# Dense work of pass 1 placed by a plan, features loaded four groups ahead, attention scores summed as head rows

## The diff under test

Pass 1: `attr` has four buffers in place of two, and a feature load is issued four groups ahead. Counts, dense matmuls and their additions are laid out by `plan_dense`, which gives the steps from 10 to 145 about the same total of assumed costs (radial groups 1.3, a count 1.0, a dense matmul 0.16); before, each block had 9 steps of counts and then 15 of dense matmuls, with the last block's additions behind the loop. Additions now go four to a step, beginning one step after their block's last matmul.

Pass 2: the scores of a group are one matmul of a 112-column strip of weights (`a_rows`, in which the columns of the group's place hold `alpha_dot` and the others zeros) with the 512 edges of `act_a` as moving data, summed in PSUM over the superblock's 14 groups. Before, four tiles of `act_a` were loaded as weights against 8 columns, copied from PSUM to SBUF once in a superblock and transposed by four matmuls. The bank of the rows alternates between 4 and 7.

```diff
-            attr = sbuf("attr", [P, 2, P], f32, st)
+            attr = sbuf("attr", [P, 4, P], f32, st)
...
+        def plan_dense():
+            items, adds = ([[] for _ in range(S1)] for _ in range(2))
+            work = [w for b in range(DB) for w in [(COUNT_COST, "count", b * BT + i) for i in range(BT)]
+                    + [(PIECE_COST, "sum", (b, i)) for i in range(PIECES)]]
+            steps = range(OFF1, S1 - END1)
+            mlp = [len(radial_groups(n)) * MLP_COST for n in range(S1)]
+            level = (sum(cost for cost, _, _ in work) + sum(mlp[n] for n in steps)) / len(steps)
+            n, left = OFF1, level - mlp[OFF1]
+            for cost, kind, item in work:
+                while left < cost / 2 and n < S1 - END1 - 1:
+                    n += 1
+                    left += level - mlp[n]
+                items[n].append((kind, item))
+                left -= cost
+                if kind == "sum" and item[1] == PIECES - 1:
+                    for i in range(BT):
+                        adds[min(n + 1 + i // ADDS, S1 - 1)].append(item[0] * BT + i)
+            return items, adds
...
+            for j in range(4):
+                load_attr(j, j)
             for j in range(2):
-                load_attr(j, j)
                 load_ea(j, j)
-            with sp.Fori(0, NG // 2 - 1) as q:
-                for j in range(2):
-                    sp.wait_ge(s_l1, q * 2 + (j + 1))
-                    load_attr(q * 2 + (j + 2), j)
-                    store1(q * 2 + j, j)
-                    load_ea(q * 2 + (j + 2), j)
+            with sp.Fori(0, NG // 4 - 1) as q:
+                for j in range(4):
+                    sp.wait_ge(s_l1, q * 4 + (j + 1))
+                    load_attr(q * 4 + (j + 4), j)
+                    store1(q * 4 + j, j % 2)
+                    load_ea(q * 4 + (j + 2), j % 2)
...
-            def score_of(g, k, j):
+            def score_of(g, k, j, odd):
                 pe.wait_ge(s_u, g + 1)
-                for t in range(TPG):
-                    last = mm(ps[:, 4, ds(k * (TPG * H) + t * H, H)], act_a[:, j, t * P:t * P + P], a_dot[:],
-                              start=True, stop=True)
-                last.then_inc(s_sc, 1)
+                mm(ps[0:GPS * H, score_bank(odd), :], a_rows[:, (GPS - 1 - k) * H:(2 * GPS - 1 - k) * H], act_a[:, j, :],
+                   start=k == 0, stop=k == GPS - 1).then_inc(s_sc, 1)
...
-                if sm == 1:
-                    pe.wait_ge(s_sccopy, b)
-                    for t in range(TPG):
-                        last = nc.tensor.transpose(ps[0:GPS * H, 7, t * P:t * P + P], scores[:, t, :], ident[:])
-                    last.then_inc(s_turn, 1)
...
             radial(NG - 1)
-            for t in range(added, DT):
-                add_dense(t, S1)
...
-                dve.wait_ge(s_turn, b + 1)
-                turned = ps[0:GPS * H, 7, :]
+                dve.wait_ge(s_sc, b * GPS + GPS)
+                turned = ps[0:GPS * H, score_bank(odd), :]
...
-                if sm == 1:
-                    dve.wait_ge(s_sc, b * GPS)
-                    V.tensor_copy(scores[:].rearrange("p t (g h) -> p g t h", g=GPS),
-                                  ps[:, 4, 0:GPS * TPG * H].rearrange("p (g t h) -> p g t h", g=GPS, t=TPG)).then_inc(s_sccopy, 1)
```

More of the change, by code:

```diff
@@ L57 @@
 PIECES = 3 * NB
-OFF1, COUNT_STEPS, SUM_STEPS = 10, 9, 15
-assert DG * TPG == DT and OFF1 + DB * (COUNT_STEPS + SUM_STEPS) <= S1 and BT * SPAN <= 512
+OFF1, END1 = 10, 8
+MLP_COST, COUNT_COST, PIECE_COST, ADDS = 1.3, 1.0, 0.16, 4
+assert DG * TPG == DT and BT * SPAN <= 512
 assert HOLD == LAG - 1 and LAG % 2 == 0 and 4 <= LAG - GPS < 6
@@ L130, in build @@
         w_value = sbuf("w_value", [P, P], f32)
-        a_dot = sbuf("a_dot", [P, H], f32)
+        a_rows = sbuf("a_rows", [P, (2 * GPS - 1) * H], f32)
         w_proj = sbuf("w_proj", [P, C], f32)
@@ L221, in build @@
             wval = sbuf("wval", [P, 2, GE], f32, st)
-            scores = sbuf("scores", [P, TPG, GPS * H], f32, st)
             seg_row = sbuf("seg_row", [GPS * H, GE], i32, st)
@@ L244, in build @@
         s_g1 = [sem(f"s_pass1_rows_{j}") for j in range(4)]
-        s_in1, s_ea = ([sem(f"s_{n}_{j}") for j in range(2)] for n in ("features_loaded", "edge_weights_loaded"))
+        s_in1 = [sem(f"s_features_loaded_{j}") for j in range(4)]
+        s_ea = [sem(f"s_edge_weights_loaded_{j}") for j in range(2)]
         s_st1 = [sem(f"s_radial_stored_{j}") for j in range(2)]
@@ L260, in build @@
         s_v, s_agg, s_accd = sem("s_weighted"), sem("s_aggregated"), sem("s_accumulated")
-        s_seg, s_sccopy, s_turn, s_shift, s_exp, s_back, s_p = (sem(n) for n in (
-            "s_segment_rows", "s_scores_copied", "s_scores_turned", "s_shifted", "s_exp", "s_p_turned", "s_p"))
+        s_seg, s_shift, s_exp, s_back, s_p = (sem(n) for n in (
+            "s_segment_rows", "s_shifted", "s_exp", "s_p_turned", "s_p"))
         s_mx, s_mxe, s_me, s_tot, s_wb = (sem(n) for n in (
@@ L303, in build @@
         placed += [(w2_bd[FC * t:FC * t + FC, FC * t:FC * t + FC], a["fc_w2"]) for t in range(2)]
-        placed += [(a_dot[K * h:K * h + K, h:h + 1], a["alpha_dot"][K * h:K * h + K, :]) for h in range(H)]
+        placed += [(a_rows[K * h:K * h + K, (GPS - 1) * H + h:(GPS - 1) * H + h + 1], a["alpha_dot"][K * h:K * h + K, :]) for h in range(H)]
         N_IN = 16 * (len(loads) + len(placed))
@@ L335, in node_rows, with count_tiles, added_tiles, beside @@
+        dense_items, dense_adds = plan_dense()
+        def count_tiles(step):
+            return [item for kind, item in dense_items[step] if kind == "count"] if step < S1 else []
+        def added_tiles(step):
+            return dense_adds[step]
+        def beside(step):
+            return spread_over(dense_items[step], 3 * len(radial_groups(step)) + 1)
         def node_rows(tab, c):
@@ L369, in all_steps4, with superblock @@
         def all_steps4(eng, step):
-            def superblock(b, quad, shift, x, sep, sc, val, sm, count=GPS):
-                for k in range(count):
+            def superblock(b, quad, shift, x, sep, sc, val, sm):
+                for k in range(GPS):
                     step(b, k, k // 2, k % 2, quad + (shift + k) // 4, (shift + k) % 4,
-                         x, k >= sep, k >= sc, k >= val, k if k < sm else None)
+                         x, k >= sep, k >= sc, k >= val, k if k < sm else None, shift // GPS)
             superblock(0, 0, 0, True, 1, 2, GPS, 0)
@@ L380, in all_steps4, with score_bank @@
             for k in range(LAG):
-                step(NSB, k, k // 2, k % 2, 0, 0, False, k < 1, k < 2, True, k if k < 6 else None)
+                step(NSB, k, k // 2, k % 2, 0, 0, False, k < 1, k < 2, True, k if k < 6 else None, NSB % 2)
+        def score_bank(odd):
+            return 7 if odd else 4
         def place_of(k):
@@ L411, in store1 @@
                 sp.dma_start(rad_tab[ds(g, 1), :, :], mrad[:, j, :]).then_inc(s_st1[j], 16)
+            for j in range(4):
+                load_attr(j, j)
             for j in range(2):
-                load_attr(j, j)
                 load_ea(j, j)
-            with sp.Fori(0, NG // 2 - 1) as q:
-                for j in range(2):
-                    sp.wait_ge(s_l1, q * 2 + (j + 1))
-                    load_attr(q * 2 + (j + 2), j)
-                    store1(q * 2 + j, j)
-                    load_ea(q * 2 + (j + 2), j)
-            for j in range(2):
-                store1(NG - 2 + j, j)
+            with sp.Fori(0, NG // 4 - 1) as q:
[4 more added lines that the diff above has]
+                    load_ea(q * 4 + (j + 2), j % 2)
+            for g in range(NG - 4, NG):
+                store1(g, g % 2)
+                if g + 2 < NG:
+                    load_ea(g + 2, g % 2)
             sp.dma_start(md_tab[NP:NW], zeros[:]).then_inc(s_padded, 16)
@@ L536, in _ @@
         def _(pool):
-            for m in (w1_bd, w2_bd, a_dot, ident, marks, sel):
+            for m in (w1_bd, w2_bd, a_rows, ident, marks, sel):
                 nc.gpsimd.memset(m[:], 0.0)
@@ L689, in l1 @@
             def l1(g):
-                j = g % 2
-                pe.wait_ge(s_in1[j], g // 2 * 16 + 16)
+                j = g % 4
+                pe.wait_ge(s_in1[j], g // 4 * 16 + 16)
                 if g:
@@ L734, in _ @@
                 work.append((window_sums, n))
-                beside = [(count, (t,)) for t in count_tiles(n)] + [(dense_sum, bi) for bi in sum_pieces(n)]
-                for (do, arg), more in zip(work, spread_over(beside, len(work))):
+                for (do, arg), more in zip(work, beside(n)):
                     if arg >= 0:
                         do(arg)
-                    for part, args in more:
-                        part(*args)
+                    for kind, item in more:
+                        if kind == "count":
+                            count(item)
+                        else:
+                            dense_sum(*item)
```

(29 more changed lines are left out.)

## The computation

```python
# layer 0
h = x @ W; deg = segment_sum(1, dst) + 1
msg = rsqrt(deg)[src] * rsqrt(deg)[dst] * h[src]
x = layernorm(x + segment_sum(msg, dst) + b)
# layer 1
message = (x @ w_src + b_src)[src] + (x @ w_dst)[dst]
rad_w = silu(silu(edge_attr_32 @ w1 + b1) @ w2 + b2) @ w3 + b3
message = (message * edge_weight1 * rad_w) @ w_sep + b_sep
msg_h = message.reshape(n_edges, 8, 16 + 16)
alpha, value = smooth_leaky_relu(msg_h[:, :, :16]), msg_h[:, :, 16:]
score = einsum('ehk,ahk->eh', alpha, alpha_dot)
att = segment_softmax(score, dst)
x = layernorm(x + segment_sum(value * att, dst) @ w_proj + b_proj)
```

## Where the time went without the edit

| | before |
|---|---|
| median time | 2320.68 us (2317.98 to 2329.02, 3 runs) |
| the profiled execution | 2334.72 us, span 2333.1 us |
| mean granted TensorE clock | 0.906 |
| TensorE matmul busy (PE) | 1938.0 us, 83% |
| TensorE weight load busy (PEld) | 1533.5 us, 66% |
| VectorE busy (DVE) | 1224.8 us, 52% |
| ScalarE busy (ACT) | 840.4 us, 36% |
| GpSimd busy (POOL) | 1444.7 us, 62% |

### Profiler output for the unedited kernel

The page is one execution under the profiler, slowest core; times in us unless marked ns, Lnnn a source line. Parts: engine busy times, 40 slices in busy tenths (PEclk is TensorE's granted clock), DMA queues, the critical chain, the costliest instruction groups (busy, mean ns, idle before and its releaser), DMA issues.

```text
span 2333.1 us, 50307 instructions
## 1 busy us (share of the span) xinstructions
PE 1938.0 (83%) x14480; PEld 1533.5 (66%) x14480; DVE 1224.8 (52%) x2833; ACT 840.4 (36%) x1993; POOL 1444.7 (62%) x1514
## 2 busy tenths in 40 slices
PE   4488888888897888755899999999999999999704
PEld 3366656666665666544678878878878788788603
DVE  9955352443435243254556655655656556566336
ACT  0155252333424233233334434434434344444113
POOL 1177776667676676325777777777777777774010
PEclk9979999999898998977899999999999999999557
DMA  3257666667675656514655555656655565564002
GB/s 88 73 165 193 196 177 182 179 175 191 167 200 168 179 177 172 153 48 130 177 159 165 163 160 158 164 154 165 164 150 163 154 167 161 155 164 125 1 0 59
DMA packets 260402, 346.55 MB, mean 149 GB/s; under 512 B 81588, under 2 KB 133748, under 8 KB 260148
## 3 DMA queue, kind: packets, MB, share of 16 engines
q1 hardware_dynamic: 215348, 251.63, 36.3%
q0 software_dynamic: 44800, 91.84, 17.2%
HBM read 277.22 MB, written 65.88 MB: 147 GB/s over the span
## 4 chain that ended last, share of the span: by engine, by line
PE 55%; DMA 12%; DVE 12%; issue 7%; POOL 4%; SPq 4%; DVEq 3%; ACT 2%; POOLq 1%; ACTq 0%
DMA attr<-in_attrT 8%; PE psum L812 7%; PE psum L795 7%; PE psum L798 6%; PE psum L804 6%; PE psum L814 4%; PE psum L686 4%; PE psum L725 4%; POOL gath L566 4%; PE psum L695 3%; PE psum L789 3%; PE psum L708 3%; PE psum L786 2%; DMA dst_row<-in_dst_row 2%; DVE mrad L1203 2%
## 5 line engine op out<-in xcount | busy, mean ns | idle before, releaser
L566 POOL DMA_INDIRECT gath<-ms_tab,src_i x784 | 789.1, 1006 | 253.3 <-issue 228.2
L566 POOL DMA_INDIRECT gath<-g_tab,src_i x616 | 603.1, 979 | 351.7 <-issue 176.1
L1018 ACT ACTIVATE pre<-psum,b_alpha 128x512 f32<-128x512 f32 x196 | 134.7, 687 | 505.4 <-PE psum L795 505.4
L1203 DVE SCALAR_TENSOR_TENSOR mrad<-psum,b,ea_row 128x512 f32<-128x512 f32 x196 | 147.0, 750 | 271.5 <-PE psum L686 271.3
L798 PEld LDWEIGHTS psum<-w_value,msg 128*128 128x128 f32 x1568 | 217.8, 201 | 100.1 <-issue 100.1
L1354 DVE TENSOR_SCALAR hotT<-dst_row,win_iota 128x512 bf16<-128x512 int32 x198 | 101.6, 513 | 254.3 <-DMA dst_row<-in_dst_row 253.7
L795 PE MATMUL psum<-msg,w_alpha 128*128 128x512 f32 x392 | 227.0, 662 | 0.0
L812 PE MATMUL psum<-onehot,wval 128*128 128x64 f32 x1568 | 212.1, 281 | 13.3 <-ACT acc L1011 8.9
L695 PE MATMUL psum<-attr,w_bd 128*128 128x128 f32 x784 | 143.9, 310 | 90.9 <-DMA attr<-in_attrT 90.1
L725 PE MATMUL psum<-counts,g_parts 128*128 128x364 bf16 x882 | 213.4, 325 | 5.7 <-DVE gcn_acc L1218 5.4
L798 PE MATMUL psum<-w_value,msg 128*128 128x128 f32 x1568 | 217.6, 284 | 0.0
(11 more groups left out here) (244 smaller groups left out, 3017.3 us busy)
## 6 DMA issues: line engine op xcount, KB each, us to landing
dst_row<-in_dst_row SPq DMA_DIRECT2D x198, 256.0 KB
ea_row<-in_ea_row SPq DMA_DIRECT2D x196, 256.0 KB
rad_tab<-mrad SPq DMA_DIRECT2D x196, 256.0 KB
mrad<-rad_tab SPq DMA_DIRECT2D x196, 256.0 KB
attr<-in_attrT SPq DMA_DIRECT2D x196, 64.0 KB
gath<-ms_tab,src_i POOLq DMA_INDIRECT x784
gath<-g_tab,src_i POOLq DMA_INDIRECT x616
md_hm<-md_tab SPq DMA_DIRECT2D x196, 32.0 KB
```

The costliest lines, as they stand in the source:

```text
L566: pool.indirect_dma_start(gath[:, n % R, t, :], None, tab, bass.IndirectOffsetOnAxis(src_i[:, at:at + 1], 0)).then_inc(sems[n % R], 16)
L1018: af(pre[:, 1 - j, :], ps[:, 2, :], ACT.Identity, bias=b_alpha[:])
L1203: stt(halves(mrad[:, j, :]), ps[:, 3:5, 0:2 * P], b3[:], halves(ea_row[:, j, :]), ALU.add, ALU.mult).then_inc(s_rad, 1)
```

## Timing with the edit

New time over old: 0.9635, so faster.

The changed kernel takes 2240.98 us (median of 4 runs, 2235.36 to 2245.87) against 2324.85 us before on the same chip (4 runs): a ratio of 0.9635, 95% interval 0.9611 to 0.9659, or some 84 us less. The profiled execution has a span of 2242.6 us against 2333.1.

A forecast was written before the change was run, and what follows sets the result against it. The prediction took pass 1 as held by TensorE and the gathers in turn, with back-to-back gathers as floor, and pass 2 by TensorE. It summed 55 + 15 - 5 = 65 us less, to 2255 us, range 2222 to 2298.

The forecast's parts named there:

- the last term: Pass 2, new score matmul: 5 us counted as lost in the sum.
- the large first term: Pass 1, features loaded four groups ahead: 55 us counted as won.
- Late features delay TensorE, TensorE delays the gathers: Pass 1: TensorE waits 74.3 us for features, gathers 74.6 us for window sums; almost all should go, 55 us counted.
- full DMA queues: Pass 1 rival: features late from full queues; only the tail's 15 us won, scores lose 27, about 2333 us; slower 0.05.
- The gathers are the floor: Pass 1: gathers then run back to back, so no more than their 74.6 us of waits can be won.
- The tail's additions: Behind pass 1's loop: 28 additions wait 0.58 us each, 16 us, moved to steps where VectorE has room; 15 counted.
- The scores of pass 2: Pass 2: wide matmul costs up to 27 us more, transposes and waits give back 15 to 31; 5 us lost counted.
- TensorE's own time counts in pass 2: Pass 2: TensorE has hardly a gap, so its own time was taken to set the pass's length.

## Afterwards

### Why the prediction was right

The time came out at 2241 us where 2255 was predicted, with a range of 2222 to 2298. **The main cause is the features of pass 1:** with four feature buffers alone, and everything else as before, the kernel took 2263.3 us, 64 of the 84 us. The new scores alone gave about 9 us by the ratio (0.9961, interval 0.9928 to 0.9993), 13 by the medians, and adding the plan of the dense work to both about 11 more. The prediction had counted 55 us for the features, 15 for the additions and 5 lost for the scores. The range held although the last term had the wrong sign, because the large first term was right in kind and in size and the misses of the others are small beside it.

**Late features delay TensorE, TensorE delays the gathers: right, 55 us counted.** After the change TensorE's 74.3 us of waits for features in 250 to 940 us are gone, GpSimd's waits for window sums fall from 74.6 to 8.6 us, and the stretch from the first to the last gather of pass 1 falls from 854.0 to 796.0 us. The chain is causal, since the buffers alone bring that stretch to 789.9 us.

**Why the features were late: the prediction said only that they were asked for late; the order of SyncE's instructions was the cause.** The prediction put the delay down to asking two groups ahead and named full DMA queues as the rival. The trace of before shows a loop: radial product, its store, the edge weights, then the feature load, 4.99 us to land in the one shown, and the radial matmuls of the next product. With the load merely moved ahead of the store, still two buffers, the kernel took 2268.5 us (ratio 0.975, interval 0.97 to 0.9799), and no wait for features was left after the first. The load then went out 0.84 us (median) after the start of the first matmul of the group that frees its buffer, in place of 4.17 us, and took as long as before to land, about 3.6 us. So the time was lost before the issue, and not in the DMA queues; how much of it was the store's wait for VectorE and how much the issuing of the store and the edge weights was not separated. Depth was not needed. In the changed kernel a load still goes out 4.2 us after such a matmul; the four buffers hide this, since a load is issued 11.5 us ahead of the matmul that uses it, where it was 4.2. That full DMA queues were not the limit shows in the rate, too: between 600 and 800 us the DMA engines moved 196 GB/s after and 178 before. In the Trainium skill, "DMA: Bandwidth & Descriptors", section "Anatomy of one DMA — SWDGE (gpsimd) path", it stands that DMA engines do not wait on semaphores and that any such wait happens on the sequencer that issues the DMA. The trace agrees, for a load that SyncE issues: the radial product ended at 703.15 us, the store that waits for it was issued at 703.34, and the feature load behind it in program order at 704.95, some 4 us after the start of the matmul that frees its buffer.

**The gathers are the floor: right for pass 1.** The prediction said that no more could be won in pass 1 than the gathers' 74.6 us of waits. After the change the gathers of pass 1 are busy 603.8 us and idle 184.0 us for nothing but issue, 787.8 of the 796.0 us that they span (busy us, mean ns | idle before):

```profile
L582 POOL DMA_INDIRECT gath<-g_tab,src_i x616 | 603.8, 980 | 292.8 <-issue 184.0
```

Four buffers alone, or the load moved ahead alone, reach 789.9 and 788.9 us, nearly that floor. With a quarter of the gathers left out of the changed kernel, pass 1 shortened by 28.8 and pass 2 by 22.7 us, and GpSimd waited for TensorE instead: the gathers pace both passes, and TensorE is 2 to 4% behind them.

**The tail's additions: right in kind, two errors that partly cancel.** The prediction took 16 us from the waits between additions alone and counted 15. The 28 additions behind the loop cost 28 times 0.85 us, 23.7 us, as the VectorE groups of before from 960 to 1093 us show:

```profile
L1218 DVE TENSOR_TENSOR gcn_acc<-gcn_acc,psum 128x13 f32 x28 | 4.7, 169 | 19.0 <-DVE gcn_acc L1218 17.9 <-issue 1.0
```

The plan takes them away; beside the four buffers and the new scores it shortened the way from the last gather of pass 1 to the first of pass 2 by 16.5 us, from 120.2 to 103.7. (That way is 129.8 us before, so 10 of its 26 us came with the other parts of the change.) But the room that the prediction gave the additions in the loop was not free: there TensorE's window sums wait 24.8 us for VectorE in 250 to 940 us, 4.7 without the plan, and the gathers take 796.0 us with the plan and 789.2 without it. Whether the additions or the rearranged matmuls cost this was not tried. About 11 us remain, by 2251.9 us without the plan and 2241.0 with it; the intervals of the two ratios (0.9649 to 0.9726, 0.9611 to 0.9659) overlap, so this part is the least sure.

**The scores of pass 2: wrong in sign, by the price of one matmul and by what paces the pass.** The prediction expected 5 us lost, because it priced the new matmul of 512 columns at the 0.95 us of the old alpha matmul. It takes 0.86 us, and the alpha matmul behind it now takes 0.86 too: the pair costs 1.72 us where score tiles and alpha cost 0.81 + 0.95 = 1.76. So nothing is lost on the wide matmul, and the transposes go; the waits before the scores stay. Alone, the new scores gave a ratio of 0.9961, and the gathers of pass 2 took 1034.4 us against 1040.5. The prediction also held that TensorE's own time counts in pass 2, since it has hardly a gap. From the first to the last gather of pass 2 TensorE's busy time fell by some 27 us, but the stretch by 6.9 us only (first before, then after; us from and to, length, then busy us by engine):

```profile
1092.50:2133.00 1040.50, 985.84 (x7494) 807.90 (x7495) 608.55 (x1106) 424.64 (x1111) 788.09 (x784) 0.96 0.59 162
```

```profile
1008.30:2041.90 1033.60, 958.54 (x6288) 685.10 (x6289) 604.24 (x1093) 422.57 (x1109) 787.49 (x783) 0.98 0.59 163
```

More was not to be had, because the gathers of pass 2 hardly wait: 25.1 us for TensorE before, 11.4 after.

The weight loads suggest why the alpha matmul was dear; no run tested this by itself. Before, its weights began to load 0.02 us ahead of its matmul, after the eight loads of the score tiles; after, 0.43 us ahead, beside the running score matmul. Weight loads (PEld) in one step, first before (the alpha matmul starts at 1502.07), then after (it starts at 1411.07):

```profile
1501.15 0.97 PEld L804 LDWEIGHTS psum<-a_dot,act_a 128*128 128x128 f32 x8
1502.05 0.30 PEld L795 LDWEIGHTS psum<-msg,w_alpha 128*128 128x128 f32 x2
```

```profile
1410.11 0.29 PEld L821 LDWEIGHTS psum<-act_a,a_rows 128*112 128x112 f32 x2
1410.64 0.19 PEld L813 LDWEIGHTS psum<-msg,w_alpha 128*128 128x128 f32 x1 [0.25 <-issue]
```

In the Trainium skill, "TensorE: Matmul & The Clock Gate", section "Step-by-step: what each phase is for", it stands that TensorE can pull a weight load ahead of matmuls in flight, so that the next weights load while the present matmul runs. These rows fit: behind the long score matmul the next load began 0.43 us early, behind the run of eight short ones, each with a load of its own, 0.02 us.

**Left open.** The plan alone, with two feature buffers, made the kernel slower: 2353.9 us, ratio 1.0129 (1.0077 to 1.0181), with gathers of pass 1 at 886.9 us. A change that wins beside another lost without it, while the loop over the store still held pass 1. Which of its parts lengthened that loop was not tried.

### What to carry to other kernels

When a load comes late, look at what stands ahead of it in the order of the engine that issues it: a store that waits for another engine's result can turn a prefetch into a loop, and moving the load ahead of it may win nearly as much as more buffers (58 and 64 us here). Take the floor from the engine that never waits before adding up gains: once the gathers ran back to back, their waits for TensorE left 9 us to win in pass 1 and 11 in pass 2, and some 27 us less of TensorE's time in pass 2 won only 7. Price a matmul in the place where it will stand, behind a long one or behind a run of short ones, and test a rearrangement together with the change that lifts the main wait, since here the plan cost 26 us alone and won about 11 beside the buffers and the new scores.

### What the runs showed of the hardware that was not expected

The same f32 matmul of 512 columns takes 0.94 us (median) from its start to that of the next when a run of short matmuls with weight loads of their own stands ahead of it, and 0.86 us behind another matmul of 512 columns. A feature load of 64 KB took about 3.6 us from issue to landing both behind a store and a load of 256 KB each and ahead of them. Two executions of an unchanged pass 1 differed by 16 us in the stretch of its gathers (854.0 and 837.8 us), 13 of them in waits for TensorE (75.8 and 62.7 us); with the waits for features gone, three kernels with the old plan of the dense work agreed within about 1 us (789.9, 788.9, 789.2).
